# Two experts' stages: rows turned two experts ahead of their products instead of one, weights split behind the gate instead of ahead of it

**Trace summary.** One profiled execution on the slowest core, in us unless ns is written; L12 is line 12 of the kernel. 1 busy time (PEld: TensorE's weight loads), 2 busy tenths in 40 slices (PEclk: granted clock), 3 DMA queues, 4 the chain that ended last, 5 costly groups with the idle time before them and its releaser, 6 DMA issues.

```text
span 2133.8 us, 32645 instructions
## 1 busy us (share of the span) xinstructions
PE 1970.7 (92%) x11134; PEld 1678.3 (79%) x11134; DVE 1316.6 (62%) x3471; ACT 1086.7 (51%) x1989; POOL 1098.8 (51%) x1251
## 2 busy tenths in 40 slices
PE   6996888689999999999999999999999974998987
PEld 4665888668888888888888888888888864898854
DVE  5996565465476575575575665665765643565477
ACT  6874666433454455454454454544544532565753
POOL 5875666453245645645545555455445236565500
PEclk9998999899999999999999999999999987899999
DMA  8434888792031120220320310110100202899878
GB/s 284 149 115 146 281 276 272 258 308 63 1 99 44 56 89 23 87 81 20 99 80 21 99 40 21 60 40 21 59 12 21 80 11 71 236 324 314 280 238 283
DMA packets 236407, 270.09 MB, mean 127 GB/s; under 512 B 25489, under 2 KB 186322, under 8 KB 236242
## 3 DMA queue, kind: packets, MB, share of 16 engines
q1 hardware_dynamic: 199122, 192.40, 28.2%
q0 software_dynamic: 28672, 67.22, 9.4%
q10 hardware_dynamic: 8448, 8.39, 1.2%
HBM read 150.35 MB, written 117.57 MB: 126 GB/s over the span
## 4 chain that ended last, share of the span: by engine, by line
PE 67%; DVE 6%; ACT 2%; issue 2%; POOL 2%; DMA 1%; SPq 0%; ACTq 0%; DVEq 0%; POOLq 0%
PE attention_ring L1944 22%; PE attention_acc L1974 15%; PE attention_acc L1964 8%; PE attention_acc L2164 2%; PE attention_ring L2154 2%; PE attention_work L2020 2%; PE attention_acc L2154 2%; PE attention_work L2037 2%; PE attention_work L2053 2%; PE attention_work L2057 2%; PE attention_ring L2189 2%; DVE attention_hid_l L1673 2%; PE attention_ring L2141 1%; PE attention_work L1932 1%; DMA home_room<-slot_rows 1%
## 5 line engine op out<-in xcount | busy, mean ns | idle before, releaser
L1673 DVE TENSOR_TENSOR attention_hid_l<-attention_gelu,attention_hid_h 128x512 fp32r<-128x512 f32 x384 | 289.1, 753 | 486.3 <-ACT attention_gelu L1316 327.3
L1313 ACT ACTIVATE attention_hid_h<-attention_ring,home_b 128x512 fp32r<-128x512 f32 x384 | 264.3, 688 | 537.4 <-PE attention_ring L1944 537.0
L1316 ACT ACTIVATE attention_gelu<-attention_ring,home_b 128x512 f32<-128x512 f32 x384 | 261.6, 681 | 0.0
L1944 PE MATMUL attention_ring<-attention_n_t_h,home_w_h 128*128 128x512 f32 x512 | 204.0, 398 | 1.6 <-DVE attention_n_t_l L1665 1.6
L1974 PE MATMUL attention_acc<-attention_hid_h,home_w_h 128*128 128x512 f32 x512 | 201.2, 393 | 2.9 <-DVE home_room L1690 1.3
L1944 PE MATMUL attention_ring<-attention_n_t_h,home_w_l 128*128 128x512 f32 x512 | 199.9, 390 | 0.0
L1974 PE MATMUL attention_acc<-attention_hid_l,home_w_h 128*128 128x512 f32 x512 | 199.6, 390 | 0.0
L1944 PE MATMUL attention_ring<-attention_n_t_l,home_w_h 128*128 128x512 f32 x512 | 199.5, 390 | 0.0
L1974 PE MATMUL attention_acc<-attention_hid_h,home_w_l 128*128 128x512 f32 x512 | 199.3, 389 | 0.0
L1155 POOL DMA_INDIRECT home_room<-expert_rows,routing_slots x128 | 136.6, 1067 | 94.9 <-issue 53.3
L1203 POOL DMA_INDIRECT slot_rows<-attention_xn,attention_slot_at x120 | 123.7, 1031 | 94.6 <-DVE attention_meta_at L1608 62.7
(11 more groups left out here) (284 smaller groups left out, 5254.7 us busy)
## 6 DMA issues: line engine op xcount, KB each, us to landing
experts_w<-in_L_ffn_w SPq DMA_DIRECT2D x64, 256.0 KB, 4.4
expert_rows<-experts_y SPq DMA_DIRECT2D x64, 256.0 KB, 3.7
slot_rows<-const_zeros SPq DMA_DIRECT2D x16, 1024.0 KB, 10.4
token_rows<-const_zeros SPq DMA_DIRECT2D x16, 1024.0 KB, 9.6
home_room<-in_L_ffn_w SPq DMA_DIRECT2D x64, 256.0 KB, 4.7
home_room<-slot_rows SPq DMA_DIRECT2D x64, 256.0 KB, 4.6
final_y_rows<-token_rows SPq DMA_DIRECT2D x32, 512.0 KB, 6.9
dispatch_x_in<-in_L_attn_x SPq DMA_DIRECT2D x16, 512.0 KB, 5.9
```

Source lines behind the costliest of these rows:

```text
L1313: act.activation(hid[n % PARTS][0][:, :], ring[n % RING][:, :], ACT.Gelu, bias=b1[:, m, c:c + 1])
L1316: act.activation(gelu[n % GELUS][:, :], ring[n % RING][:, :], ACT.Gelu, bias=b1[:, m, c:c + 1]).then_inc(ring_free, 1)
L1673: dve.tensor_tensor(hid[n % PARTS][1][:, :], gelu[n % GELUS][:, :], hid[n % PARTS][0][:, :].bitcast(fp32), ALU.subtract).then_inc(hid_read ...
L1944: last = pe.matmul(ring[n % RING][:, :], w1[m][wp][:, k, c * P:(c + 1) * P], rows_t[xp][:, k, :], start=(q == 0), stop=(q == 2 * len(TERMS ...
```

**Timings so far.**

| | before |
|---|---|
| median of three runs | 2129.96 us |
| profiled execution, its own time | 2135.53 us |
| span in the profile | 2133.8 us |
| granted TensorE clock, mean | 0.97 |
| PE busy | 1970.7 us (92%) |
| DVE busy | 1316.6 us (62%) |
| ACT busy | 1086.7 us (51%) |
| POOL busy | 1098.8 us (51%) |
| DMA moved | 270.09 MB, mean 127 GB/s |
| `experts_w<-in_L_ffn_w`, 256 KB, x64 | 4.4 us median to landing |
| `expert_rows<-experts_y`, 256 KB, x64 | 3.7 us median to landing |
| `experts_xg<-xn_rows` gathers (L653), x128 | mean 1045 ns on POOL |

**Task.**

```python
def reference(x, ...):
    x = x + 0.5 * _L0_ffn_ref(_layernorm(x), ...)
    x = x + _L0_attn_ref(_layernorm(x), ...)
    x = x + 0.5 * _L0_ffn_ref(_layernorm(x), ...)
    return x

def _L0_ffn_ref(hidden_states, rms_w, gate_w, w13, w2, sw_gate, sw_up, sw_down):
    ...
    buf = jnp.zeros((E, CAP + 1, Hh), x.dtype).at[se, pos_c].set(x[tok])
    xb = buf[:, :CAP]
    gu = jnp.einsum('ech,ehf->ecf', xb, w13)
    g, u = jnp.split(gu, 2, axis=-1)
    hact = jax.nn.silu(g) * u
    yb = jnp.einsum('eci,eih->ech', hact, w2)
    ...
    shared = jax.nn.silu(x @ sw_gate) * (x @ sw_up) @ sw_down
    out = (moe_out + shared).reshape(B, S, Hh) + residual
    return out
```

**Change tried.** The high and low parts of the rows get a third buffer (new SBUF tensors in the first stage, an idle pair of tiles in the second). The rows of expert e + 3 instead of e + 2 are turned, rounded and split in step e. The weights keep two buffers; those of expert e + 3 are rounded and split at the end of step e, behind gate(e + 1) and gated(e + 1), where those of e + 2 were rounded and split at its head. The banks of turned rows stay two.

```diff
--- before.py
+++ after.py
@@ -583,7 +583,7 @@
 def experts(nc, outer, tag, consts, routing, w, xn_d, y_d, home=None):
 
 
-    R, F = 4, 2
+    R, F, X = 4, 2, 3
     fr = mybir.dt.float32r
     with ExitStack() as ctx:
         kit = Kit(nc, ctx, outer, tag)
@@ -592,7 +592,7 @@
         w13_hi, w13_lo = [[sb(f"w13_{part}{s}", [P, KD, 2 * INNER], fr) for s in range(F)] for part in ("hi", "lo")]
         w2 = [sb(f"w2_{s}", [P, D]) for s in range(R)]
         xg = [sb(f"xg{s}", [P, CH, D]) for s in range(R)]
-        x_hi, x_lo = [[sb(f"x_{part}{s}", [P, KD, CAP], fr) for s in range(F)] for part in ("hi", "lo")]
+        x_hi, x_lo = [[sb(f"x_{part}{s}", [P, KD, CAP], fr) for s in range(X)] for part in ("hi", "lo")]
         silu = [sb(f"silu{s}", [P, CAP]) for s in range(F)]
         hidden = [sb(f"hidden{s}", [P, CAP]) for s in range(F)]
         y = [sb(f"y{s}", [P, CH, D]) for s in range(R)]
@@ -665,9 +665,9 @@
 
             def round_rows(e):
                 act.wait_ge(turned, e + 1)
-                if e >= F:
-                    act.wait_ge(gate_up_ready, e - F + 1)
-                act.activation(x_hi[e % F][:, :, :], ps_t[e % F][:, :, :], ACT.Copy).then_inc(x_rounded, 1)
+                if e >= X:
+                    act.wait_ge(gate_up_ready, e - X + 1)
+                act.activation(x_hi[e % X][:, :, :], ps_t[e % F][:, :, :], ACT.Copy).then_inc(x_rounded, 1)
 
             def gate(e):
                 act.wait_ge(gate_up_ready, e + 1)
@@ -686,14 +686,17 @@
             round_weights(1)
             round_rows(1)
             gate(0)
+            round_rows(2)
+            round_weights(2)
             for e in range(EXPERTS):
-                if e + 2 < EXPERTS:
-                    round_rows(e + 2)
-                    round_weights(e + 2)
+                if e + 3 < EXPERTS:
+                    round_rows(e + 3)
                 if e:
                     copy_y(e - 1)
                 if e + 1 < EXPERTS:
                     gate(e + 1)
+                if e + 3 < EXPERTS:
+                    round_weights(e + 3)
                 if home and e % 8 == 7 and e // 8 < 6:
                     home.round(act, e // 8)
             copy_y(EXPERTS - 1)
@@ -710,9 +713,9 @@
 
             def split_rows(e):
                 dve.wait_ge(x_rounded, e + 1)
-                if e >= F:
-                    dve.wait_ge(gate_up_ready, e - F + 1)
-                dve.tensor_tensor(x_lo[e % F][:, :, :], ps_t[e % F][:, :, :], x_hi[e % F][:, :, :].bitcast(fp32), ALU.subtract).then_inc(x_split, 1)
+                if e >= X:
+                    dve.wait_ge(gate_up_ready, e - X + 1)
+                dve.tensor_tensor(x_lo[e % X][:, :, :], ps_t[e % F][:, :, :], x_hi[e % X][:, :, :].bitcast(fp32), ALU.subtract).then_inc(x_split, 1)
 
             def gated(e):
                 dve.wait_ge(silu_ready, e + 1)
@@ -726,12 +729,15 @@
             split_weights(1)
             split_rows(1)
             gated(0)
+            split_rows(2)
+            split_weights(2)
             for e in range(EXPERTS):
-                if e + 2 < EXPERTS:
-                    split_rows(e + 2)
-                    split_weights(e + 2)
+                if e + 3 < EXPERTS:
+                    split_rows(e + 3)
                 if e + 1 < EXPERTS:
                     gated(e + 1)
+                if e + 3 < EXPERTS:
+                    split_weights(e + 3)
                 if home and e % 8 == 7 and e // 8 < 6:
                     home.subtract(dve, e // 8)
 
@@ -756,7 +762,7 @@
                     n = 0
                     for k in range(KD):
                         for wt, xt in terms:
-                            last = pe.matmul(ps_gu[e % F][:, half, :], wt[e % F][:, k, half * INNER:(half + 1) * INNER], xt[e % F][:, k, :], start=(n == 0), stop=(n == 2 * len(terms) - 1))
+                            last = pe.matmul(ps_gu[e % F][:, half, :], wt[e % F][:, k, half * INNER:(half + 1) * INNER], xt[e % X][:, k, :], start=(n == 0), stop=(n == 2 * len(terms) - 1))
                             n += 1
                 last.then_inc(gate_up_ready, 1)
 
@@ -772,9 +778,10 @@
             turn(0)
             turn(1)
             gate_up(0)
+            turn(2)
             for e in range(EXPERTS):
-                if e + 2 < EXPERTS:
-                    turn(e + 2)
+                if e + 3 < EXPERTS:
+                    turn(e + 3)
                 if e + 1 < EXPERTS:
                     gate_up(e + 1)
                 down(e)
@@ -937,13 +944,13 @@
         def flat(tile, form):
             return tile[:, :, :].rearrange(form)
 
-        WR, YR, EF = 8, 4, 2
+        WR, YR, EF, EX = 8, 4, 2, 3
         e_w13 = split_up(room, 10240, 4, 512, "p (k f) -> p k f", k=KD) + split_up(room, 0, 4, 512, "p (k f) -> p k f", k=KD)
         e_w2 = [room[:, 6144 + s * D:6144 + (s + 1) * D] for s in range(WR)]
         xg = split_up(room, 4096, YR, 512, "p (c d) -> p c d", c=CH)
         y = split_up(room, 2048, YR, 512, "p (c d) -> p c d", c=CH)
         w13_hi, w13_lo = [split_up(flat(tile, "p k n -> p (k n)"), 0, EF, 512, "p (k f) -> p k f", k=KD) for tile in n_t]
-        x_hi, x_lo = [split_up(flat(tile, "p k n -> p (k n)"), 0, EF, 512, "p (k n) -> p k n", k=KD) for tile in m_t]
+        x_hi, x_lo = [split_up(flat(tile, "p k n -> p (k n)"), 0, 2, 512, "p (k n) -> p k n", k=KD) + [spare[:, :].rearrange("p (k n) -> p k n", k=KD)] for tile, spare in zip(m_t, hid[0])]
         e_silu, e_hidden = [[flat(tile, "p k d -> p (k d)")[:, s * CAP:(s + 1) * CAP] for s in range(EF)] for tile in state]
         xn_last = t_rows[:, :, :]
         who = gelu[0][:, 0:EXPERTS * CH].bitcast(u32).rearrange("p (e c) -> p e c", c=CH)
@@ -1395,9 +1402,9 @@
 
             def round_rows(e):
                 act.wait_ge(slots_turned, e + 1)
-                if e >= EF:
-                    act.wait_ge(gate_up_ready, e - EF + 1)
-                act.activation(x_hi[e % EF], ps_t[e % EF], ACT.Copy).then_inc(xe_rounded, 1)
+                if e >= EX:
+                    act.wait_ge(gate_up_ready, e - EX + 1)
+                act.activation(x_hi[e % EX], ps_t[e % EF], ACT.Copy).then_inc(xe_rounded, 1)
 
             def gate(e):
                 act.wait_ge(gate_up_ready, e + 1)
@@ -1821,9 +1831,9 @@
 
             def split_rows(e):
                 dve.wait_ge(xe_rounded, e + 1)
-                if e >= EF:
-                    dve.wait_ge(gate_up_ready, e - EF + 1)
-                dve.tensor_tensor(x_lo[e % EF], ps_t[e % EF], x_hi[e % EF].bitcast(fp32), ALU.subtract).then_inc(xe_split, 1)
+                if e >= EX:
+                    dve.wait_ge(gate_up_ready, e - EX + 1)
+                dve.tensor_tensor(x_lo[e % EX], ps_t[e % EF], x_hi[e % EX].bitcast(fp32), ALU.subtract).then_inc(xe_split, 1)
 
             def gated(e):
                 dve.wait_ge(silu_ready, e + 1)
@@ -2151,7 +2164,7 @@
                     n = 0
                     for k in range(KD):
                         for wt, xt in terms:
-                            last = pe.matmul(ps_gu[e % EF][:, half, :], wt[e % EF][:, k, half * INNER:(half + 1) * INNER], xt[e % EF][:, k, :], start=(n == 0), stop=(n == 2 * len(terms) - 1))
+                            last = pe.matmul(ps_gu[e % EF][:, half, :], wt[e % EF][:, k, half * INNER:(half + 1) * INNER], xt[e % EX][:, k, :], start=(n == 0), stop=(n == 2 * len(terms) - 1))
                             n += 1
                 last.then_inc(gate_up_ready, 1)
 
@@ -2168,6 +2181,7 @@
             turn_slots(0)
             turn_slots(1)
             gate_up(0)
+            turn_slots(2)
             def f_turn(g):
                 pe.wait_ge(f_normed, GT * (g + 1))
                 if g:
@@ -2198,8 +2212,8 @@
                 last.then_inc(f_down_ready, 1)
 
             for e in range(EXPERTS):
-                if e + 2 < EXPERTS:
-                    turn_slots(e + 2)
+                if e + 3 < EXPERTS:
+                    turn_slots(e + 3)
                 if e + 1 < EXPERTS:
                     gate_up(e + 1)
                 if e == EXPERTS - 6:
```

**Estimate beforehand.** TensorE was taken to set the pace in both stages while nothing stops it. First-stage terms -6 + 3 + 1 = -2 us, second stage zero, say 1 us more from clock and small waits: 2127 us, range 2114 to 2139.

**After the run.** New time over old: 1.0249, so slower.

| | before | after |
|---|---|---|
| median | 2131.14 us (8 runs) | 2185.02 us (8 runs) |
| ratio of the times | | 1.0249, 95% interval 1.0228 to 1.0269 |
| profiled execution, its own time | 2135.53 us | 2184.48 us |
| span in the profile | 2133.8 us | 2182.7 us |
| PE busy | 1970.7 us (92%) | 1983.0 us (91%) |

The change makes the kernel 2.5% slower. The two spans differ by 48.9 us: the second stage is 41.5 us longer, the first 8.4, and all the rest together 1.0 shorter. So the larger loss is where the prediction had put a zero.

The account below looks back on a forecast made before the run.

Parts of the forecast that it names:

- The second stage was put at zero: Second experts' stage: TensorE busy 25.00 of 25 us, so earlier turning and splitting give nothing; zero in the sum.
- The first stage's loop: First stage, weight load to rounding to y copy to next load: 5.55 us for two experts becomes 6.05.
- the risk: First stage: loads landing in 4.4 us make two experts take 6.4 us, adding 12 us over 60 experts: 2139 us.
- the sum had -2: First stage: -6 us at large roundings, +3 for sixteen experts, +1 for turning a third expert at the start.
- The six large roundings: First stage: eight experts with one 1.9 us rounding take 26.1 us instead of 27.1, six times 1 us saved.
- The term for the sixteen experts without one: First stage: sixteen experts with no large rounding lose about 0.2 us each, about 3 us.
- The 2.3 us waits behind the six large subtractions: First stage: gate and up products' 2.3 us wait for low weights goes, as two experts' splits precede the subtraction.
- this successor: First stage: with the low-weights wait gone, the hidden product is held up instead, one expert later; no size given.

**Why the prediction was wrong.**

The forecast was 2127 us, no measurable change; the kernel took 2185.02 us against 2131.14. The main cause is where the second stage's row loads stand in SyncE's list: behind a wait for a y product that is now only one step, not two, ahead of the use of the rows. With the loads in that list reordered so that two steps lie between again, and all else of the change kept, the kernel took 2142.61 us, 42 us less.

**The second stage was put at zero, and it lost about 42 us: this is the step that failed.** The reasoning was that TensorE is busy for 25.00 of 25 us there, so earlier turning could give nothing. That bounds the gain, not the loss. What was not asked is when the rows, now needed one expert earlier, can have arrived. SyncE issues the rows' load right behind the load of w2, the weights of the y product, which waits for the y product that frees its buffer. Before, the turn came two steps after that wait, and the rows had 5.0 us to land (issued at 1900.63, turned at 1905.60). After, it comes one step after it, TensorE waits, and landing, turn, gate and up, and y form a loop of two experts: 3.1 us from a turn to the next w2 load behind a y product, 0.4 to the rows' load and 3.1 to 3.7 to its landing, 3.3 to 3.6 us an expert, where 3.45 was measured and 2.73 before. Two runs show the cause. With the whole change kept and the w2 loads issued one place later, the kernel took 2142.61 us and TensorE was busy for 25.00 of 25 us again. With nothing of the change and the w2 loads issued one place earlier, it took 2173.85 us, 44 us above the kernel before. The third pair of row buffers did not help in either case: with the w2 loads as they were, the rows came too late to use it, and with the loads later TensorE was busy throughout and the stage took 205.3 us, against 202.2 before.

The Trainium skill, "DMA: Bandwidth & Descriptors", section "Anatomy of one DMA — SWDGE (gpsimd) path", says of DMA in general that "any semaphore wait happens on the issuing sequencer before dispatch". The trace agrees for these loads, which SyncE issues: its queue stood 125.4 us in the w2 loads' waits (83.2 before), and the load of rows behind one was issued 0.4 us after it.

**The first stage's loop was seen, and sized at its better end.** The prediction said that rounding the rows now lies between the rounding of the weights and the y copy, behind which the next loads are issued, and it put the loop at 6.05 us for two experts by a load that landed in about 4.0 us. It gave 6.4 us as the risk, with landings of 4.4. So the mechanism was right and the term mis-sized. A stretch late in the stage showed exactly that: 4.42 us to the rounding, 6.42 for the loop. ScalarE's waits for weights rose from 19.0 to 65.2 us. With the change in this stage alone the kernel took 2141.18 us, ratio 1.0050 (1.0033 to 1.0066), about 11 us slower where the sum had -2. The six large roundings were forecast 26.1 us apart instead of 27.1; they stood 27.5 us apart on average. The term for the sixteen experts without one was a little small too: half of 6.05 us against half of 5.55 is 0.25 us an expert, 4 us and not 3. Issuing those loads one expert earlier took the waits to 0.4 us and the time to 2113.03 us, so it was the order and not the DMA queues' limit.

**The 2.3 us waits behind the six large subtractions were to go; they moved.** The prediction had the weights' splits go ahead of the subtraction, and so the wait vanish. But the hidden product queues on VectorE behind the same subtraction, and at five of the six TensorE waited 2.6 to 2.7 us for it, 13.3 us in all, where its waits for low weights fell only from 17.3 to 12.1 us. The prediction named this successor and left it without a price. With the weights loaded one expert earlier it was at most 0.6 us. Even so no gain of the change could be shown: the kernel before with the same earlier loads took 2113.20 us, as fast as with the first stage's change (2113.03).

**What to carry to other kernels.**

Before a consumer is moved one step ahead, follow its input back to the issue of its load and count the steps between the last wait in that queue and the use, the waits of its neighbours in the queue included; more buffers do nothing if that distance shrinks. A stage in which the engine is busy all the time can't gain from being fed earlier, and can still lose. A load issued behind a store inherits the store's wait: here, issuing the first stage's weight loads one expert earlier, ahead of the store, took 28 us off the kernel with the first stage's change and 16 us off the kernel before.

**What the runs showed of the hardware.**

Loads landed sooner when less was moved: the rows of the second stage took a median of 4.6 us in the kernel before, and 3.7 us in the changed one, whose stage ran slower (some 330 against 260 GB/s). With the w2 loads issued later in the changed kernel it was 4.8 us at 330 GB/s, and with them issued earlier in the kernel before 3.9 us at 256. The Trainium skill, "DMA: Bandwidth & Descriptors", section "Latency and other measured facts", has the memory's access latency rise with its load; these medians go the same way. So a loop through a landing gives a little back as it slows, and a median read at full traffic prices it too high: with 4.6 us the loop would be 4.05 us an expert, where 3.45 was measured.

The granted clock did not answer every stall alike. In the kernel before, with waits of TensorE of 2.3 us behind the large subtractions, the first stage's stretches of 27 us that held one mostly show a mean of 0.94, so a part of each at the lower level, 1.2 GHz; with its loads of gate and up weights issued one expert earlier the waits were 1.8 us, and the stretches from 229 to 391 us all show 1.00, the upper level of 2.4 GHz. How much of the 16 us won there is the clock was not measured.
